# Order of VectorE's work at the seam between two graph layers: block 6's low part of the Q/K rows one pair earlier

## The chip, the cores and the metric

One core of a Trainium2 chip. The metric is device time in microseconds (us), as a median of several executions. Engines are called PE (TensorE), DVE (VectorE), ACT (ScalarE), POOL (GpSimd) and SP (SyncE, which here only issues DMAs).

## The reference

4096 nodes, 128 features. Two graph layers run over the same 4096x4096 0/1 matrix `adj`, each followed by a residual and a layer norm:

```
Wh = x @ W; e = leaky_relu(f1[:, None] + f2[None, :]) + 0.5 * cv[:, None]
x = layernorm(x + elu(softmax(where(adj > 0, e, -9e15)) @ Wh))
Qn, Kn = cos_normalize(x @ Wq.T), cos_normalize(x @ Wk.T)
att = softmax(where(adj > 0, Kn @ Qn.T, -9e15))
x = layernorm(x + 0.5 * (att @ x) + 0.5 * x)      # rows without an edge keep x
```

## The kernel before

**Blocks and units.** Rows go in eight blocks of 512. In each block the 4096 columns go in 16 units (pairs) of 256. Layer 1 computes weights on ACT and DVE and sums them on PE (line 568). A block's finish makes x1 (the layer's output rows), their transpose, Q and K rows, their norms, and the transposed Q/K in two fp16 parts: a high part (ACT, line 282) and a low part (DVE, `fin_dve_low`, line 449), which is what the high part leaves over. All of this for a block uses PSUM banks 2 and 3, called `QB`; the transposes of the next block's x1 go to bank 3 too (`E0`).

**Layer 2** makes for each unit: scores on PE (six matmuls, lines 1538 to 1540), an exp on ACT (line 1280), a cast to fp16 on DVE (line 1413, the high part), the rest of it on DVE (line 1417, the low part), and sums on PE (six matmuls, lines 1548 to 1550), which run three units behind the scores (`LAG_1`). ACT also seeds the score banks with the mask for the unit two ahead (line 583).

**The seam.** Layer 2's first 32 units, p = 0 to 31, run in an order written out by hand (`SEQ`), since Q/K of blocks 6 and 7 aren't there yet. Between them each engine has a list of what it does of layer 1's rest at which p. On DVE it is the dictionary `rest`: p gives (part, steps between cast and low part, steps behind the low part); a part is a generator, and a step runs it to its next yield. A step on a generator that has ended does nothing. `x1` is block 7's x1, `low` is block 6's low part, `norms` and `normed` are the norms of blocks 6 and 7, `low_last` is block 7's low part.

On PE, at p = 11, ahead of its scores:

```
if p == 11:
    pe.wait_ge(fin.qk_done, NB)
    fin_pe_x1t(pe, fin, NB - 1)
```

`fin.qk_done` is raised by `fin_dve_low`; `fin_pe_x1t` waits for `x1_ready` and transposes block 7's x1 into `E0`. At p = 12 PE makes block 7's Q and K rows (line 306). ACT makes block 6's high part at p = 9, ahead of the exp of p = 9; at p = 11 it copies the transposed x1 (line 254), keeps x1 and v (lines 258, 262), and at p = 13 squares Q and K (line 267).

**Mask data.** `adj` comes in chunks n of 512 rows by 1024 columns (four units): POOL issues two DMAs a chunk (`load`, line 506), SP then four transposing DMAs a chunk (`turn`, line 500) into the tile that ACT seeds from. POOL's order in layer 2 is written out:

```
fin_pool_norms(pool, fin, NB - 1)
for n in range(8, 15):
    load_more(n)
with pool.Fori(0, 4) as e:
    fin_pool_rstd(pool, last_norm, e)
```

`load_more(n)` waits until chunk n - 4 has been turned. So chunks 8 to 14 stand behind block 7's norms (line 295), and the root for layer 2's block 0 (line 289, `fin_pool_rstd`) stands behind chunk 14. DVE waits for that root in `finish_rows(0)`, between the cast and the low part of a unit of block 2. SP takes chunks strictly in order: `turn` waits for the chunk's load, and before it for the seeds that used the tile last.

Of the kernel before, what the change touches and what calls it, by code (L numbers as in the profile page):

```python
# [76 lines left out]
def build(nc, x, adj, cv, W, a, Wq, Wk, out, spread=SPREAD):  # L77
# [20 lines left out]
    with ctx:  # L98
# [219 lines left out]
        def fin_dve_x1(dve, f, e, ch):  # L318

            ch.begin(e)  # L320
            dve.wait_ge(f.ex_ready, e + 1)
            hf, yf = H[:, :, :].rearrange("p c f -> p (c f)"), Y[:, :, :].rearrange("p c f -> p (c f)")
            exf = EX[:, :, :].rearrange("p c f -> p (c f)")
            xb = XN[:, bass.ds(e * SUBS, SUBS), :].rearrange("p c f -> p (c f)")
            ch.step(nc.vector.scalar_tensor_tensor(out=hf, in0=hf, scalar=0.0, in1=xb, op0=ALU.max, op1=ALU.add))
            yield
            ch.wait()
            ch.step(nc.vector.scalar_tensor_tensor(out=yf, in0=exf, scalar=-1.0, in1=hf, op0=ALU.add, op1=ALU.add))
            yield
            ch.wait()  # L330
            yield from norm(dve, ch, f, e)
            nc.vector.nop().then_inc(f.x1_ready, 1)
            ch.end()
# [112 lines left out]
        def fin_dve_low(dve, f, e):  # L446

            dve.wait_ge(f.qk_high, e + 1)
            nc.vector.scalar_tensor_tensor(out=QK[:, 1:4:2, bass.ds(e * ROWS, ROWS)], in0=QB, scalar=QK_SCALE,
                                           in1=QK[:, 0:4:2, bass.ds(e * ROWS, ROWS)], op0=ALU.mult,  # L450
                                           op1=ALU.subtract).then_inc(f.qk_done, 1)
            yield
# [952 lines left out]
        def attention_dve(dve):  # L1405
# [57 lines left out]
            def last_block():  # L1463
# [33 lines left out]
                for c in range(2):  # L1497
# [8 lines left out]
            x1, low, normed = fin_dve_x1(dve, fin, NB - 1, xc), fin_dve_low(dve, fin, NB - 2), \  # L1506
                fin_dve_normed(dve, fin, NB - 1, qc)
            low_last, done = fin_dve_low(dve, fin, NB - 1), finish(0)
            rest = {0: [(head, 0, 9)], 2: [(norms, 1, 2)], 3: [(norms, 1, 1)], 4: [(norms, 9, 0), (x1, 0, 1)],
                    5: [(x1, 1, 2)], 6: [(x1, 2, 2)], 7: [(x1, 2, 2)], 8: [(x1, 2, 2)], 9: [(x1, 9, 0)],  # L1510
                    10: [(low, 1, 0)], 13: [(normed, 1, 2)], 14: [(normed, 1, 2)], 15: [(normed, 2, 2)],
                    16: [(normed, 9, 9)], 20: [(low_last, 1, 0)], 28: [(done, 2, 2)], 31: [(done, 1, 1)]}
            for p in range(2 * UN):
                unit(p, p % 4, p < 4, rest.get(p, ()))
# [109 lines left out]
        with nc.Block() as block:  # L1624
# [28 lines left out]
            @block.vector  # L1653
            def _(dve):
                wide = opening_dve(dve)
                with dve.If(wide < 1):
                    attention_dve(dve)
                with dve.Else():
                    general_dve(dve)
                    attention_dve(dve)  # L1660
# [31 lines left out]
```

## Time and profile before

| | |
|---|---|
| median of 3 runs | 665.74 us (663.1 to 666.33) |
| profiled execution | 666.06 us, its span 664.1 us |
| PE busy | 636.4 us (96%) |
| DVE busy | 525.9 us (79%) |
| ACT busy | 520.7 us (78%) |
| POOL busy | 131.1 us (20%) |
| mean granted TensorE clock | 0.993 |

The span runs from the first to the last instruction of the profiled execution; what lies around it is 1.96 us. The seam of the 32 hand-ordered units lies at about 301 to 395 us, layer 2's loop over the later blocks behind it. A matmul's end in the trace is modelled, so the step from one start to the next says more of PE's rate than a duration does.

### The profile page before, as it was taken

How to read it: one execution, taken by the hardware profiler on the slowest of the kernel's cores; microseconds unless marked ns; L12 is line 12 of the kernel's file. 1: busy time of each engine (PE TensorE's matmuls, PEld its weight loads, DVE VectorE, ACT ScalarE, POOL GpSimd, SP SyncE). 2: the span in 40 equal slices, each digit the busy share in tenths (PEclk: the TensorE clock that was granted, in tenths of full speed). 3: DMA queues.
4: the chain of work that ended last, by engine and by line, in shares of the span. 5: the costliest groups of instructions: out<-in, count | busy, mean ns of one | idle time of the engine just before them, and what ended most of it. 6: DMA issues, size and time to landing. Idle time of an engine off the chain costs nothing.

```text
span 664.1 us, 12636 instructions
## 1 busy us (share of the span) xinstructions
PE 636.4 (96%) x4194; PEld 441.9 (67%) x4194; DVE 525.9 (79%) x960; ACT 520.7 (78%) x754; POOL 131.1 (20%) x168
## 2 busy tenths in 40 slices
PE   6899999999999999999989989999999999999994
PEld 6599999999999999996444434444444444444442
DVE  4875957888888889897958758888877878778785
ACT  3594846787878787777969878988989889898883
POOL 3121114222222222210505012021111111101010
PEclk9999999999999999999989999999999999999998
DMA  6999999998989898977999999999898999942001
GB/s 145 104 87 106 94 76 108 106 96 88 95 90 97 88 98 87 98 86 108 88 127 97 126 89 112 118 121 117 98 104 116 103 112 109 95 87 41 16 0 36
DMA packets 142019, 62.54 MB, mean 94 GB/s; under 512 B 104736, under 2 KB 141984, under 8 KB 141984
## 3 DMA queue, kind: packets, MB, share of 16 engines
q0 software_dynamic: 34816, 33.56, 59.3%
q1 hardware_dynamic: 107168, 28.55, 28.1%
q8 instruction: 17, 0.28, 0.2%
q14 instruction: 18, 0.15, 0.1%
HBM read 136.53 MB, written 2.10 MB: 209 GB/s over the span
## 4 chain that ended last, share of the span: by engine, by line
PE 78%; SPq 6%; DVE 5%; DMA 4%; issue 3%; ACT 2%; POOL 1%; DVEq 0%; POOLq 0%; ACTq 0%
PE x_banks L568 31%; PE x_banks L1548 6%; PE x_banks L1549 6%; PE x_banks L1550 6%; PE t_banks L1538 6%; PE t_banks L1539 6%; PE t_banks L1540 6%; SPq L500 6%; DMA turned<-stage 3%; PE t_banks L980 2%; PE x_banks L306 2%; DMA stage<-in_adj_dram 1%; PE t_banks L938 1%; DVE work L1417 1%; DVE work L1413 1%
## 5 line engine op out<-in xcount | busy, mean ns | idle before, releaser
L568 PE MATMUL x_banks<-wh,work 128*128 128x129 f32 x2048 | 246.0, 277 | 2.6 <-DVE work L865 2.1
L568 PEld LDWEIGHTS x_banks<-wh,work 128*128 128x128 f32 x2048 | 236.2, 192 | 6.0 <-DVE work L865 3.3
L506 POOL DMA_DIRECT2D stage<-in_adj_dram x128 | 94.7, 742 | 324.9 <-DMA turned<-stage 270.2
L583 ACT ACTIVATE t_banks<-turned 128x1024 f32<-128x1024 uint8 x128 | 131.5, 1028 | 6.5 <-PE t_banks L576 1.6
L1538 PE MATMUL t_banks<-qk_t 128*128 (+1 forms) x256 | 97.6, 381 | 0.9 <-ACT t_banks L583 0.8
L1548 PE MATMUL x_banks<-work,v_parts 128*128 128x512 f16 x256 | 97.0, 379 | 0.5 <-DVE work L1417 0.5
L1539 PE MATMUL t_banks<-qk_t 128*128 (+1 forms) x256 | 97.4, 380 | 0.0
L1540 PE MATMUL t_banks<-qk_t 128*128 (+1 forms) x256 | 97.3, 380 | 0.0
L1549 PE MATMUL x_banks<-work,v_parts 128*128 128x512 f16 x256 | 97.0, 379 | 0.0
L1550 PE MATMUL x_banks<-work,v_parts 128*128 128x512 f16 x256 | 97.0, 379 | 0.0
L1280 ACT ACTIVATE work<-t_banks,p_shift 128x1024 f32<-128x1024 f32 x64 | 71.1, 1111 | 21.2 <-PE t_banks L1540 21.2
L722 ACT ACTIVATE ratio_more<-r_rows,col_factors 128x512 f32 (+1 forms) x128 | 85.1, 722 | 2.7 <-DVE work L865 2.7
L1280 ACT ACTIVATE ratio_more<-t_banks,p_shift 128x1024 f32<-128x1024 f32 x64 | 71.1, 1110 | 17.4 <-PE t_banks L1540 17.3
L722 ACT ACTIVATE work<-r_rows,col_factors 128x512 f32 (+1 forms) x128 | 82.9, 721 | 2.1 <-DVE work L865 1.6
L1417 DVE TENSOR_TENSOR work<-work 128x1024 f16<-128x1024 f32 x64 | 78.3, 1223 | 2.9 <-POOL rstd L289 1.2
L1417 DVE TENSOR_TENSOR work<-ratio_more,work 128x1024 f16<-128x1024 f32 x64 | 78.2, 1222 | 1.3
L1413 DVE CAST work<-work 128x1024 f16<-128x1024 f32 x64 | 44.8, 701 | 39.6 <-ACT work L1280 34.8
L1413 DVE CAST work<-ratio_more 128x1024 f16<-128x1024 f32 x64 | 44.6, 696 | 28.3 <-ACT ratio_more L1280 25.6
L865 DVE SCALAR_TENSOR_TENSOR work<-ratio_more,t_banks 128x1024 f32<-128x1024 f32 x36 | 43.9, 1221 | 19.5 <-ACT ratio_more L722 14.6
L865 DVE SCALAR_TENSOR_TENSOR work<-work,t_banks 128x1024 f32<-128x1024 f32 x36 | 43.4, 1219 | 13.2 <-PE t_banks L980 4.7
L289 POOL TENSOR_TENSOR rstd<-rstd,minus_half 128x4 f32<-128x4 f32 x15 | 18.9, 1262 | 150.7 <-DVEq L362 82.4
L1538 PEld LDWEIGHTS t_banks<-qk_t 128*128 128x128 f16 x256 | 25.1, 98 | 31.7 <-ACT t_banks L583 2.9
(157 smaller groups left out, 628.8 us busy)
## 6 DMA issues: line engine op xcount, KB each, us to landing
stage<-in_adj_dram POOLq DMA_DIRECT2D x128, 256.0 KB, 8.3
turned<-stage SPq DMA_TRANSPOSE x184, 5.5
x_rows<-in_x_dram SPq DMA_DIRECT2D x4, 512.0 KB, 5.9
out_dram<-y SPq DMA_DIRECT2D x7, 256.0 KB, 6.2
out_dram<-h_exp SPq DMA_DIRECT2D x2, 128.0 KB, 2.1
w_ext<-in_L_gnn_W_dram SPq DMA_DIRECT2D x1, 64.0 KB, 1.8
w_raw<-in_L_gnn_Wq_dram SPq DMA_DIRECT2D x1, 64.0 KB, 2.1
w_raw<-in_L_gnn_Wk_dram SPq DMA_DIRECT2D x1, 64.0 KB, 1.9
```

What stands on the lines that cost most here:

```text
L568: last = nc.tensor.matmul(ACC[:, c, 0:P + 1], WM[:, u % 4, i:i + P], V0[:, jt, :], start=(jt == 0 and c % 2 == 0), stop=(jt == NT - 1), sk ...
L583: return nc.scalar.activation(T[:, slot, :, :], turned(q, v), ACT.Copy, scale=MASK_DROP, bias=-MASK_DROP)
L722: last = nc.scalar.activation(R[u % 4][:, h * ROWS:(h + 1) * ROWS], RB[:, bass.ds(b * ROWS, ROWS)], ACT.Copy, scale=BD[:, 1, jt:jt + 1])
L1280: nc.scalar.activation(P32[ring], T[:, slot, :, :].rearrange("p h i -> p (h i)"), ACT.Exp, scale=1.0 / (QK_SCALE * QK_SCALE), bias=PB[:, 0 ...
L1413: nc.vector.tensor_copy(PH[:, slot, :], P32[slot]).then_inc(hi_done, 1)
L1417: nc.vector.tensor_tensor(PL[:, slot, :], P32[slot], PH[:, slot, :], ALU.subtract)\
L1538: nc.tensor.matmul(s, qhi, khi, start=False, stop=False, skip_group_check=True)
L1539: nc.tensor.matmul(s, qhi, klo, start=False, stop=False, skip_group_check=True)
L1540: last = nc.tensor.matmul(s, qlo, khi, start=False, stop=False, skip_group_check=True)
L1548: nc.tensor.matmul(X[:, k, :], VV[:, 0, jt, :], PH[:, slot, i], start=(jt == 0), stop=False)
L1549: nc.tensor.matmul(X[:, k, :], VV[:, 0, jt, :], PL[:, slot, i], start=False, stop=False)
L1550: last = nc.tensor.matmul(X[:, k, :], VV[:, 1, jt, :], PH[:, slot, i], start=False, stop=(jt == NT - 1))
```

## The change

In DVE's list for the seam, the entry for p = 10, which held only block 6's low part (`low`), is gone. The low part stands instead in the entry for p = 9 (the tenth unit), ahead of that entry's x1 part; both lie between the cast and the low part of unit 9.

```
-                    5: [(x1, 1, 2)], 6: [(x1, 2, 2)], 7: [(x1, 2, 2)], 8: [(x1, 2, 2)], 9: [(x1, 9, 0)],
-                    10: [(low, 1, 0)], 13: [(normed, 1, 2)], 14: [(normed, 1, 2)], 15: [(normed, 2, 2)],
+                    5: [(x1, 1, 2)], 6: [(x1, 2, 2)], 7: [(x1, 2, 2)], 8: [(x1, 2, 2)], 9: [(low, 1, 0), (x1, 9, 0)],
+                    13: [(normed, 1, 2)], 14: [(normed, 1, 2)], 15: [(normed, 2, 2)],
```

## Rows read from the trace of the kernel before

**Rows 1.** PE's waits over the span: us in total, times, longest.
```profile
PE x_banks L300 <- DVE qk_t L449: 3.7, 1, 3.7
...
PE x_banks L1548 <- DVE work L1417: 0.5, 1, 0.5
```

**Rows 2.** DVE's timeline: start, duration, line, operation, idle before and its releaser.
```profile
331.31 0.69 DVE L1413 CAST work<-work 128x1024 f16<-128x1024 f32 x1 [0.21 <-DVE y L412]
332.04 1.23 DVE L1417 TENSOR_TENSOR work<-work 128x1024 f16<-128x1024 f32 x1
333.18 0.69 DVE L1413 CAST work<-ratio_more 128x1024 f16<-128x1024 f32 x1
333.78 1.22 DVE L449 SCALAR_TENSOR_TENSOR qk_t<-x_banks,qk_t 128x1024 f16<-128x1024 f32 x1
```

**Rows 3.** PE's timeline around its longest wait of the seam.
```profile
330.98 0.38 PE L1550 MATMUL x_banks<-work,v_parts 128*128 128x512 f16 x1
335.06 1.11 PE L300 MATMUL x_banks<-ident,y 128*128 128x128 f32 x4 [3.69 <-DVE qk_t L449]
335.96 0.63 PE L1538 MATMUL t_banks<-qk_t 128*128 128x512 f16 x1
...
337.97 0.38 PE L1540 MATMUL t_banks<-qk_t 128*128 128x512 f16 x1
338.19 0.38 PE L1548 MATMUL x_banks<-work,v_parts 128*128 128x512 f16 x1
```

**Rows 4.** ACT's timeline of the same stretch.
```profile
327.48 1.01 ACT L282 ACTIVATE qk_t<-x_banks 128x1024 f16<-128x1024 f32 x1
...
336.21 0.59 ACT L254 COPY x_t<-x_banks 128x512 f32<-128x512 f32 x1 [3.56 <-PE x_banks L300]
...
338.39 1.11 ACT L1280 ACTIVATE ratio_more<-t_banks,p_shift 128x1024 f32<-128x1024 f32 x1 [0.55 <-PE t_banks L1540]
```

**Rows 5.** Stretches: length, PE busy, granted clock, DMA share, GB/s.
```profile
334.00:334.50 0.50, 0.00 (x0) 0.92 1.17 118
335.00:335.50 0.50, 0.44 (x2) 0.50 1.08 109
384.00:386.00 2.00, 0.83 (x6) 1.00 1.07 80
```

**Rows 6.** POOL's timeline: block 7's norms and the loads behind them.
```profile
350.14 2.18 POOL L295 TENSOR_TENSOR norms<-norms,minus_half 128x8 f32<-128x8 f32 x1 [19.82 <-DVEq L362]
352.29 4.82 POOL L506 DMA_DIRECT2D stage<-in_adj_dram  x6
```

**Rows 7.** Chain that ended last, 350 to 410 us: start, us, what.
```profile
368.84 5.72 SPq L500
...
390.30 12.01 DMA turned<-stage
...
404.54 1.04 POOL rstd L289
```

**Rows 8.** DVE's timeline, first unit behind that root.
```profile
405.60 1.23 DVE L1417 TENSOR_TENSOR work<-work 128x1024 f16<-128x1024 f32 x1 [1.23 <-POOL rstd L289]
```

**Rows 9.** SP's timeline: the last transposing DMA of chunk 7.
```profile
353.06 1.27 SPq L500 DMA_TRANSPOSE turned<-stage  x1
```

**Rows 10.** SP's waits, 345 to 362 us.
```profile
SPq L498 <- DMA stage<-in_adj_dram: 7.7, 1, 7.7
```

**Rows 11.** Stretches with the DMA share, columns as in rows 5.
```profile
350.80:354.00 3.20, 3.20 (x17) 1.00 0.53 98
354.00:362.00 8.00, 8.00 (x43) 1.00 1.07 92
```

**Rows 12.** DMA queues, 364 to 366 us: packets, MB, share of 16 engines.
```profile
q0 software_dynamic: 207, 0.21, 111.0%
```

**Rows 13.** DMA queues, 368 to 370 us.
```profile
q0 software_dynamic: 192, 0.18, 95.0%
q1 hardware_dynamic: 192, 0.05, 17.9%
```

## The prediction

> **What bounds the kernel now.** I read PE's waits first, then the timelines of PE, DVE and ACT around the longest one, then the chain of waits behind it, and last POOL, SP and the DMA queues on that chain. PE is busy 96% of the span, so only what keeps PE idle, or slow, sets the end. Its longest wait in the seam is one of 3.7 us: the transposes of block 7's x1 (line 300, unit p = 11) wait for DVE's low part of block 6 (line 449) [rows 1]. The timeline shows both ends: PE's last matmul before it starts at 330.98 and ends at 331.36, the low part ends at 333.78 + 1.22 = 335.00, and the transposes start at 335.06 [rows 2, 3]. When PE comes back its granted clock is 0.50, the lower of its two levels, 1.2 GHz; it fell inside the stretch 334.0 to 334.5, that is about 3.1 us after PE's last matmul [rows 5]. So the wait is paid twice: as idle time and as slow matmuls.
>
> The reader should then see a second thing. From 350 us on, the chain that ended last leaves PE. It goes through POOL's norms of block 7 (350.14), the loads queued behind them (352.29), SP's transposing DMAs, one of which takes 12.01 us to land, and back to POOL: the root for layer 2's block 0 starts only at 404.54 [rows 6, 7]. DVE waits 1.23 us for it [rows 8], and PE 0.5 us for DVE [rows 1]. PE was only 0.5 us ahead of that chain. Whatever PE gains in the seam it keeps only as far as this chain moves too.
>
> **The change part by part.**
>
> *Nothing is added or removed.* DVE does the same instructions. The low part moves from behind unit 10's cast to behind unit 9's cast. The x1 part listed with it is empty: counting x1's yields (16 steps; 1 at p = 4, 3 at p = 5, then 4 each at p = 6, 7, 8) the generator ends at p = 8, and the trace agrees, since unit 9's cast at 331.31 follows x1's last operation (line 412) after 0.21 us [rows 2]. So x1_ready is raised before 331.31 and moves by nothing.
>
> *When the low part can run.* It needs ACT's high part, which ended at 327.48 + 1.01 = 328.49 [rows 4], so it doesn't wait. It starts one cast behind 331.31, where a cast followed without a wait takes 333.78 − 333.18 = 0.60: at 331.91, and ends at 333.13 [rows 2]. That is 335.00 − 333.13 = 1.87 us earlier, which is the low part of unit 9 and the cast of unit 10 that no longer stand ahead of it.
>
> *PE's idle time.* The transposes start at 333.19: idle 1.83 us instead of 3.70. Gain 1.87.
>
> *PE's clock.* At the lower level the transposes take 335.96 − 335.06 = 0.90, so 0.45 at the full one; the six score matmuls take 338.19 − 335.96 = 2.23, against six of the full-level step 338.19 − 337.97 = 0.22, which is 1.32 [rows 3]. Together 0.45 + 0.91 = 1.36 us. Is it got back? PE would be idle 1.83 us, less than the 3.1 us after which the clock fell here. In 384 to 386 us PE is idle 1.17 us of 2.00 and the clock stays at 1.00 [rows 5]. 1.83 is nearer to that than to 3.1, so I take all 1.36; the bound on the other side is 0.
>
> PE's own sum: 1.87 + 1.36 = 3.23 us.
>
> *What is pushed back.* Unit 9's low part moves behind the 1.22 us low part and ends near 334.3 instead of 333.27; unit 10's cast moves by about 1.1 and its low part not at all, since the same work lies ahead of it. Sums of unit 9 are at p = 12 on PE. With the gain, PE gets there at about 333.19 + 0.45 + 1.32 (scores 11) + 1.32 (sums 8) + 1.7 (Q and K) + 1.32 (scores 12) = 339.3: 5 us of cover. ACT's exp 13 waits for unit 10's low part, which does not move. So these cost nothing; without the cover the price would be 1.1 us.
>
> *Is ACT next?* Behind the transposes ACT makes three copies and then exp 11: from 336.21 to 338.39 is 2.18, of which 0.55 is idle [rows 4]. With the transposes at full clock its copies start near 333.8 and exp 11 at 335.4, which is 0.3 behind the scores. PE needs nothing of exp 11 before scores 13 at about 340.6, whose bank ACT seeds at about 337.5. Cost nothing.
>
> *The loads.* POOL's norms, and with them the loads of chunks 8 to 10, move with PE by 3.23: the first load from 352.29 to about 349.1 [rows 6], its packets from 354.0 to 350.8. DMA is half idle there: the share is 0.53 in 350.8 to 354.0, against 1.07 behind [rows 11]. But the half that is used is chunk 7's transposing DMAs, whose issue PE does not move (SP issues them back to back, 1.27 us each, the last at 353.06 [rows 9]). So two bounds for how far the chain of loads moves. If the engines' share is what is limited, 3.2 x 0.53 / 1.07 = 1.6 us of work is only displaced, and the chain moves by 3.2 − 1.6 = 1.6. If the load stream costs only what a transposing DMA beside it takes, the price is smaller: the loads' queue moves 0.21 MB in 2 us alone and 0.18 beside transposing DMAs, 14% less [rows 12, 13]; one more such DMA lasts some 5 us beside loads (5.72 in one row [rows 7]), so one and a bit cost 0.7 to 0.9, and the chain moves by about 2.4. With no price at all it moves by 3.23. I take 2.4: the load stream is the row nearest to what happens, loads being the longer work of the two; 1.6 and 3.2 are the bounds.
>
> The Trainium skill's page "DMA: Bandwidth & Descriptors", section "Queues, rings and completion order", says that each DMA engine goes round the queues with work, a packet from one and then a packet from the next. Here the two queues have 192 packets each in 2 us [rows 13], so the trace agrees. By that rule the moved loads take turns with chunk 7's remaining transposing DMAs instead of following them, which speaks for less than the full gain; by it alone, with the share as the limit, the sum would be the 1.6 above, and the time about 664.1.
>
> *Where both meet.* The first unit of block 2 starts its sums at the later of PE's own arrival (0.5 us earlier than before's meeting point, and 3.23 more: 3.7) and the root (2.4). The root is later, so 2.4 us is what is kept. Behind it PE has no wait of that size that would give anything back: its wait list shows none.
>
> Against the profiled execution's 666.06 us the forecast is 663.66. The median of the three runs is 0.32 lower, 665.74, so 663.3 for the median.
>
> **Rivals.**
>
> *The chain moves whole.* The DMA engines have room between the bursts, and chunk 7's transposing DMAs are few. Then PE's own 3.23 is kept: 665.74 − 3.2 = 662.5. Against it: the last of chunk 7 already ran beside loads, and a second one will now.
>
> *The clock falls all the same.* For it: 1.83 us is longer than the idle time that I can show at full clock (1.17). Then PE keeps 1.87 of its own, the loads start 1.87 earlier, give back some 0.8, and 1.1 is left: 664.6.
>
> *Nothing arrives.* The chain of loads is set by something that doesn't move, such as the 12.01 us landing [rows 7] behind competing loads. Then the root stays at 404.54 and DVE's wait there grows from 1.23 to 4.5 us: 665.7.
>
> *Slower.* SP's queue. If chunk 7's last two transposing DMAs are each held at SP as long as the 5.72 us one, they cost 2 x (5.72 − 1.27) = 8.9 us. SP had waited 7.7 us for chunk 8's load [rows 10]; with the load 3.2 earlier only 4.5 of that is left. So chunk 8's turn would start 4.4 after the load's new landing, which is 1.2 later than before, and the root with it: 665.74 + 1.2 = 666.9. It decides only if the two lose more than 7.7 us together. Against it: SP's first two issues beside loads went at the quick rate, only later ones were held.
>
> **How the numbers follow.** Forecast 663.3: 0.45. Chain whole, 662.5: 0.23. Clock falls, 664.6: 0.14. Nothing arrives, 665.7: 0.12. Slower, 666.9: 0.06. A measurement of this kernel tells about 0.5%, 3.3 us, from no change, and the three runs before spread over 3.2 us themselves. The range 661.8 to 666.2 takes in the first four cases with some scatter; the likeliest one's own range is 662.5 to 664.1. Faster by over 0.5% means below 662.4: half of the second case and a quarter of the first, 0.24. Slower by over 0.5% means above 669.1, which even the slower case reaches only with scatter: 0.03. Within 0.5%: 0.73.
>
> **What the profile would show.** The low part about 0.6 us behind unit 9's cast; PE's wait at line 300 about 1.8 us; the granted clock 1.00 through it and score matmuls of unit 11 at 0.22 steps; POOL's norms about 3.2 us earlier; chunk 7's last transposing DMAs beside q0 traffic; POOL's root about 2.4 us earlier and DVE's wait for it about 2 us (1.23 + 3.23 − 2.4). The prediction is wrong if the clock falls, if the root moves by less than 1.6 or if DVE's wait is gone.

## The result and the profile after

The changed kernel takes 659.64 us (median of 7, 658.46 to 661.66) beside 663.89 us (662.91 to 667.88) of the kernel before: ratio 0.9925, 95% interval 0.9898 to 0.9953. That is 5.0 us of 665.74, between 3.1 and 6.8 (the two medians alone are 4.3 us apart). The ratios of this document leave out the few executions that lay over 1.5% above the fastest of the same kernel. The forecast was 663.3 with a range from 661.8, so the direction was right and the size too small: 2.4 us were forecast.

Two of PE's waits in the changed kernel, over the span:

```profile
PE x_banks L300 <- DVE qk_t L449: 1.8, 1, 1.8
...
PE x_banks L1557 <- ACT out_t L1288: 1.5, 1, 1.5
```

The wait of 3.7 us is one of 1.8. The second, for ACT's copy ahead of line 1557, is as long as it was. And the 0.5 us wait for DVE's low part behind the root [rows 1] is gone. DVE's and PE's timelines show the move:

```profile
327.76 0.69 DVE L1413 CAST work<-work 128x1024 f16<-128x1024 f32 x1 [0.21 <-DVE y L412]
328.37 1.22 DVE L449 SCALAR_TENSOR_TENSOR qk_t<-x_banks,qk_t 128x1024 f16<-128x1024 f32 x1
329.50 1.22 DVE L1417 TENSOR_TENSOR work<-work 128x1024 f16<-128x1024 f32 x1
```

```profile
329.64 0.66 PE L300 MATMUL x_banks<-ident,y 128*128 128x128 f32 x4 [1.84 <-DVE qk_t L449]
330.14 0.38 PE L1538 MATMUL t_banks<-qk_t 128*128 128x512 f16 x1
330.35 0.38 PE L1539 MATMUL t_banks<-qk_t 128*128 128x512 f16 x1
```

The low part now follows unit 9's cast by 0.6 us, where it stood two operations later [rows 2]. Measured from that cast, PE's transposes start at 1.88 us instead of 3.75. They take 0.50 us from start to the first score matmul instead of 0.90 [rows 3], and the score matmuls step by 0.21 to 0.22 instead of 0.43 (before, the first two start at 335.96 and 336.39, with the clock at 0.50). The granted clock (the column behind PE's count) stays at 1.00 through the wait and behind it:

```profile
327.40:329.40 2.00, 0.40 (x2) 1.00 1.12 113
329.40:332.40 3.00, 2.76 (x15) 1.00 1.14 116
```

POOL's timeline, from the loads of chunks 8 to 10 (the first line) to the root, and the DVE operation behind the root:

```profile
345.53 4.82 POOL L506 DMA_DIRECT2D stage<-in_adj_dram  x6
...
386.88 1.42 POOL L506 DMA_DIRECT2D stage<-in_adj_dram  x2 [0.55 <-DMA turned<-stage]
396.73 1.03 POOL L289 TENSOR_TENSOR rstd<-rstd,minus_half 128x4 f32<-128x4 f32 x1 [8.42 <-DVEq L1451]
```

```profile
397.79 1.22 DVE L1417 TENSOR_TENSOR work<-work 128x1024 f16<-128x1024 f32 x1 [0.18 <-POOL rstd L289]
```

Here is what the forecast missed. Chunk 14's load, behind which the root stands, goes at 386.88, and POOL then waits 8.42 us for DVE. Before, DVE waited 1.23 us for POOL [rows 8]. By the prediction's own list of signs ("if DVE's wait is gone") it is wrong. The chain that ended last says the same in one line: SP's queue, a long part of the chain in 350 to 400 us before [rows 7], has no share left (0%, over the whole span).

```profile
PE 87%; DVE 5%; ACT 4%; issue 3%; DMA 1%; SPq 0%; DVEq 0%; ACTq 0%
```

One more thing the two traces show must not be read as the change's: unit 9's cast starts at 327.76 here and at 331.31 before [rows 2], and the change does nothing before that cast. The changed kernel's span in three stretches, up to the seam's first cast, to unit 9's cast, and to the end:

```profile
0.00:300.36 300.36, 292.07 (x2585) 1.00 0.95 99
300.36:327.76 27.40, 27.19 (x133) 1.00 0.77 89
327.76:656.60 328.84, 315.14 (x1479) 0.99 0.81 92
```

### The profile page after: what moved, and what is told of

The parts are those of the page before. It is cut to its first block, busy times and chain, and to the rows that moved or that the text cites. A ratio compares the mean times of both kernels' runs of the same rounds, so it can differ in the third digit from the quotient of the medians.

```text
span 656.6 us, 12636 instructions
## 1 busy us (share of the span) xinstructions
PE 634.4 (97%) x4194; PEld 441.8 (67%) x4194; DVE 525.8 (80%) x960; ACT 520.2 (79%) x754; POOL 131.0 (20%) x168
## 4 chain that ended last, share of the span: by engine, by line
PE 87%; DVE 5%; ACT 4%; issue 3%; DMA 1%; SPq 0%; DVEq 0%; ACTq 0%
PE x_banks L568 32%; PE t_banks L1538 8%; PE t_banks L1540 8%; PE t_banks L1539 8%; PE x_banks L1550 7%; PE x_banks L1548 7%; PE x_banks L1549 7%; PE t_banks L980 2%; PE x_banks L306 2%; PE t_banks L938 1%; DVE work L1417 1%; PE x_banks L315 1%; PE x_banks L928 1%; PE x_banks L945 1%; DVE work L1413 1%
```

## The experiments

Each run left a trace, and times beside the kernel before on the same chip. The times scatter widely (the kernel before alone went from 661 to 675 us in its timed executions), so the traces, cut at unit 9's cast, tell more. "Clock" is what the lower clock cost in the seam: where unit 12's cast comes, measured from unit 9's, against 11.20 us (its place in the three traces of before's order of DVE's work in which the clock stayed up), less what the edit itself moves.

```
kernel                        first cast  unit 9 to end  PE idle L300  clock  DVE waits for root
before (four traces)
  first                         303.90       332.79         3.69       1.34        1.23
  second                        302.96       333.54         3.71       1.44        1.94
  third                         300.26       332.53         3.69       1.68        0.18
  fourth                        300.74       333.97         3.70       1.68        1.94
changed, first                  300.36       328.84         1.84       0           0.18
changed, again                  306.73       329.16         1.82       0           0.18
before, root early              300.92       332.68         3.69       1.68        0.19
changed, root early             304.72       329.06         1.82       0           0.18
before, zero matmuls            304.13       338.17         1.98       0           4.91
before, zero + root early       303.06       330.83         1.97       0           0.19
before, chunks 8, 9 ahead       305.23       330.97         3.69       0           0.19
before, low part behind         305.95       332.25         3.10       1.43        1.23
before, scores first            299.66       331.44         2.41       1.49        0.92
changed, scores first           300.74       327.65         0.53       0           0.18
```

From the seam's first cast to unit 9's it is 27.39 to 27.42 us in all fourteen. The first cast itself comes anywhere from 299.66 to 306.73 us, with and without the change; that is most of the scatter.

**The changed kernel again (no edit).**

> The changed kernel once more, timed beside the kernel before. Theory (seam only): PE gains 3.3 us by itself (idle 1.9 less, clock 1.4) and up to 0.5 us more where before's root for layer 2's block 0 was late, so a gain of 3.3 to 3.8 us. Rival (the chain of loads was late by more than 0.5 us in most of before's executions): a gain of 4.5 us or more, and it would be before that varies, not the changed kernel. Second rival (the 3.5 us that the two traces differ by ahead of the seam is of the change): DVE's cast of unit 9 starts near 327.8 us here and never there in a trace of before.

Measured: ratio 0.9923 (0.9893 to 0.9953), as in the first comparison. Its trace has unit 9's cast at 334.14, later than any trace of before: the 3.5 us ahead of the seam are chance, and the second rival falls. From that cast on it takes 329.16 us beside 328.84.

**The kernel before, three more traces (no edit).**

> The kernel before once more, for a second trace. Theory: PE's wait at the transposes of block 7's x1 is 3.7 us again and the clock falls again, as both are set by the order of DVE's work. What lies ahead of the seam (the cast of unit 9 at 331.3 in the first trace, 327.8 in that of the changed kernel) varies by itself: anything from 327.5 to 331.5. The wait for the root behind chunk 14 is open: 0 to 4 us.

> The kernel before, a third trace, for how its late root and its clock vary. Theory: 27.4 us from the seam's first cast to unit 9's cast, PE idle 3.7 us, the clock falls while PE is idle or just behind it, DVE waits 1 to 5 us for the root; the stretch up to the seam anywhere from 299.5 to 307 us.

> The kernel before, a fourth trace, with the same expectation as the third: if DVE's wait for the root is over 1 us in all four, the late root is a steady part of before's time; if it is missing in some, it comes by chance.

Measured: PE's idle time is 3.7 us in all four traces, and the clock fell in all four, but not at the same moment. In the first and second it fell while PE was idle (at 334.42 and 333.67 us), in the third and fourth only after PE was back. The third:

```profile
331.00:331.50 0.50, 0.09 (x1) 1.00 1.13 113
331.50:332.00 0.50, 0.50 (x5) 0.80 1.19 120
```

PE's last matmul before the wait ended some 4.1 us earlier there, 3.9 in the fourth trace and 3.3 in the second, against 3.1 in the first [rows 5]. The price follows from that: 1.68 us in the two where PE was at work for the whole slow stretch, and less by about half of the slow time that PE was still idle in the others (0.64 us idle in the first, 1.34; 0.44 in the second, 1.44). The root was late in three of four. So neither price is fixed: 1.34 to 1.68 us for the clock, and for the root a wait of DVE of 0.18 to 1.94 us, which PE feels less 0.75 us (1.23 gives 0.5 [rows 1], 1.94 gives 1.2).

**The root one chunk earlier.** POOL's list in both kernels:

```
-            for n in range(8, 15):
+            for n in range(8, 14):
                 load_more(n)
             with pool.Fori(0, 4) as e:
                 fin_pool_rstd(pool, last_norm, e)
-                for n in range(15, 19):
+                for n in range(14, 18):
                     load_more(n, e)
             fin_pool_rstd(pool, last_norm, 4)
+            load_more(30)
             load_more(31)
```

> The kernel before with POOL's root for each layer 2 block put one chunk earlier (ahead of chunk 14, 18, ...). Theory (the late root costs before only some 0.5 us): 0.3 to 0.8 us faster than before. Rival (the late root costs it more in unprofiled runs and makes its spread): 1 to 3 us faster, with a smaller spread than before's 663 to 668. PE's 3.7 us wait in the seam stays.

> The changed kernel with POOL's root one chunk earlier in the same way. Theory: the root isn't late any more in the changed kernel (POOL waited for DVE in its trace), so nothing within 0.5 us against the changed kernel; against the kernel before with the early root it is 3.3 us, PE's own part of the gain with the chain of loads taken out.

Measured: before with it 0.9969 (0.9934 to 1.0004) against before, the changed kernel with it 0.9913 (0.988 to 0.9945). The traces: the late root is gone from both, and from unit 9's cast to the end they take 332.68 and 329.06 us. The difference, 3.62 us, is PE's own gain without any root: the gate (the earlier low part, which ends PE's wait sooner), 1.87, and the clock, which cost 1.68 in that execution, together 3.55. On the changed kernel the edit does nothing (329.06 beside 328.84 and 329.16), since its root wasn't late. Whether it speeds up the kernel before stays open by the times, whose interval reaches 1.

**Eight zero matmuls in the gap.** The kernel before; the matmuls add zeros to unit 11's score bank (not shown: POOL sets `zero16` to zero at the kernel's start and raises `zero_ready`):

```
                 if p == 11:
+                    pe.wait_ge(zero_ready, 1)
+                    pe.wait_ge(seeded, 12)
+                    for _ in range(8):
+                        nc.tensor.matmul(T[:, 1, 0, :], zero16[:, :], QK[:, 2, 0:ROWS], start=False, stop=False,
+                                         skip_group_check=True)
                     pe.wait_ge(fin.qk_done, NB)
```

> The kernel before with eight matmuls of a zero matrix (8 x 0.216 = 1.7 us of PE work that adds zeros to unit 11's score bank) ahead of PE's wait at p = 11. They fit in the 3.7 us that PE is idle. Theory (the idle time is paid a second time in clock): idle is 1.9 us, the clock stays at the full level, score matmuls step by 0.22, and 1.3 to 1.4 us are gained against before. Rival (clock falls whatever stands in the gap, or what it costs is hidden): 0.

Measured: PE works longer, waits 1.98 us, starts the transposes at the same offset (3.74 us behind unit 9's cast, 3.75 before), and the score matmuls are at full step:

```profile
331.41 1.89 PE L1585 MATMUL t_banks<-qk_t,zero 128*128 128x512 f16 x8
335.27 0.66 PE L302 MATMUL x_banks<-ident,y 128*128 128x128 f32 x4 [1.98 <-DVE qk_t L451]
335.77 0.38 PE L1541 MATMUL t_banks<-qk_t 128*128 128x512 f16 x1
335.98 0.38 PE L1542 MATMUL t_banks<-qk_t 128*128 128x512 f16 x1
```

Unit 12's cast comes 1.34 us earlier than in the first trace of before. So the clock's price is one of its own beside the gate's. The times can neither show nor deny it: 0.9982 (0.9946 to 1.0019) is 1.2 us less than before, about what the clock alone gives, but the interval reaches past 1. The profiled execution was the longest of its twelve, 671.68 us, and its trace shows where such a gain can go:

```profile
PE x_banks L1551 <- DVE work L1420: 4.2, 1, 4.2
```

```profile
408.14 1.22 DVE L1420 TENSOR_TENSOR work<-work 128x1024 f16<-128x1024 f32 x1 [4.91 <-POOL rstd L291]
```

This is my rival "nothing arrives" in one execution, and it cost more than that rival allowed for: block 7's norms came 1.35 us earlier and the root 2.3 us later (75.55 us behind unit 9's cast instead of 73.23). The wait was long enough for the clock to fall a second time, at 408.46 us. PE came back at 409.51 and its next matmuls stepped by 0.43 again, up to 415.02, which is some 2.8 us more. Wait and clock, 4.2 + 2.8, are nearly all of the 7.3 us by which this stretch (338.17) is longer than the next experiment's (330.83), where the root is early.

**Zero matmuls and the early root together.**

> The kernel before with the eight zero matmuls ahead of PE's wait and POOL's root one chunk earlier: clock kept, late root taken out, idle gate unchanged. From unit 9's cast to the end the traces so far give 332.7 with the early root alone (clock penalty in it 1.7) and 329.1 for the changed kernel. Theory (what is left against the changed kernel is only the gate, 1.87): 331.0 +- 0.2 us. Rival (the zero matmuls cost something of their own): 331.5 or more.

Measured: 330.83 us from unit 9's cast to the end, where 331.0 was expected; timed 0.9985 (0.9955 to 1.0015), whose interval holds both no change and the 2.4 us that the traces show against the mean of before. Against the changed kernel's 329.06 with the early root, 1.77 us are left, and the gate alone is 1.87. The sum of PE's own part closes.

**The low part one place further down.** In DVE's list for p = 9: `(low, 0, 1)` instead of `(low, 1, 0)`, from `before`:

> Low part of block 6 at p = 9 too, but behind unit 9's low part instead of ahead of it: half of the move. The gate is 0.7 us earlier than before (unit 10's cast alone no longer ahead of it) and not 1.9: idle about 3.05 us. Theory: 0.7 us faster if the clock still falls, 2.1 if it doesn't; an idle of 3.05 is just below the 3.1 after which it fell, so I expect that either can be, 0.7 being likelier.

Measured: ratio 0.9965 (0.9934 to 0.9997). PE idle 3.10 us, and the clock fell 2.6 us after PE's last matmul had ended (at 333.40):

```profile
335.50:336.00 0.50, 0.00 (x0) 1.00 1.25 129
336.00:336.50 0.50, 0.01 (x1) 0.53 1.11 113
```

Half the move gives a third of the gate (0.60 us) and none of the clock: 332.25 us from unit 9's cast to the end, against a mean of 333.21 of the four before and 329.00 of the change.

**Unit 11's scores ahead of the wait.** PE's `rest(11)` goes behind `scores` of p = 11:

```
                 scores(b, u, p, p % 2)
+                if p == 11:
+                    pe.wait_ge(fin.qk_done, NB)
+                    fin_pe_x1t(pe, fin, NB - 1)
```

> The changed kernel, and PE makes the scores of unit 11 ahead of the wait and the transposes of block 7's x1 instead of behind them (1.3 us of work moved into 1.8 us of idle). Theory (what is left of the wait is still paid one to one): 1.3 us faster than the changed kernel, PE idle 0.5 us. Rival (ACT, or the chain of loads, is next): less than 0.5 us faster, with a wait of PE for exp or seed, or DVE waiting for the root.

> The kernel before with unit 11's scores ahead of the wait on PE in the same way: PE idle 2.4 us instead of 3.7. Theory: 1.3 us of idle saved and the clock kept, 1.4 more: 2.7 faster than before. Rival (the clock still falls at 2.4 us idle): 1.3 or less.

Measured, on the changed kernel: ratio 0.9925 (0.9891 to 0.9959) against before. The times can't tell it from the changed kernel, the trace can: PE's wait is 0.53 us, unit 12's cast comes 8.04 us behind unit 9's instead of 9.34, and the stretch to the end is 327.65 us, 1.2 to 1.5 less than the changed kernel's two traces. No wait of PE or DVE took its place:

```profile
PE x_banks L1557 <- ACT out_t L1288: 1.5, 1, 1.5
PE t_banks L1538 <- ACT t_banks L583: 0.6, 2, 0.4
PE x_banks L300 <- DVE qk_t L449: 0.5, 1, 0.5
```

On the kernel before: ratio 0.995 (0.9917 to 0.9983), the idle time 2.41 us, and the clock fell in it, at about 330.45, 2.05 us after PE's last matmul had ended (328.40). I had expected it to be kept:

```profile
330.00:330.50 0.50, 0.00 (x0) 0.95 1.17 118
331.00:331.50 0.50, 0.50 (x3) 0.50 1.04 105
```

**Chunks 8 and 9 ahead of the norms.** The kernel before, POOL only (chunk 8's first load and chunk 14's in its timeline are below):

```
+            for n in range(8, 10):
+                load_more(n)
             fin_pool_norms(pool, fin, NB - 1)
-            for n in range(8, 15):
+            for n in range(10, 15):
                 load_more(n)
```

> The kernel before with the loads of chunks 8 and 9 ahead of block 7's norms in POOL's order, so that they start as soon as chunks 4 and 5 are turned. Theory A (my prediction's: the chain of loads ends earlier by part of what it starts earlier): the root is not late, DVE's wait for it under 0.3 us, tail from unit 9's cast to the end 332.3. Theory B (what decides when chunk 14's load goes is how loads and transposing DMAs fall among each other, not when the first load starts): the root can be late by anything from 0 to 5 us, and chunk 11's and 14's loads move by several us in either direction.

Measured: ratio 0.999 (0.9958 to 1.0023). The root isn't late, as theory A has it, but neither is it in one of the four traces of before. What tells the theories apart is how far chunk 14's load moves for how far chunk 8's does:

```profile
344.77 1.43 POOL L506 DMA_DIRECT2D stage<-in_adj_dram  x2 [13.13 <-DMA turned<-stage]
...
398.98 1.43 POOL L506 DMA_DIRECT2D stage<-in_adj_dram  x2 [14.57 <-DMA turned<-stage]
```

Measured from unit 9's cast (332.63 here), chunk 8's load goes 8.8 us earlier than in the first trace of before and chunk 14's 5.2 earlier (66.4 against 402.88 − 331.31 = 71.6). In the changed kernel it is 3.2 and 12.5 (59.1), with the zero matmuls 1.3 earlier and 2.5 later (74.1). One can't be worked out from the other: theory B holds. The stretch to the end is 330.97 us where theory A had 332.3; the clock, below, makes up the difference.

This trace has a second result. PE is idle 3.69 us, as before, and here the clock does not fall:

```profile
332.70:336.40 3.70, 0.02 (x1) 1.00 1.13 115
336.40:339.40 3.00, 3.00 (x16) 1.00 1.14 114
```

## Why the prediction was too small

*The gate, 1.87 us: right.* 3.75 − 1.88 = 1.87 in the traces. That x1's part of the entry is empty was right too: line 449 follows the cast, line 1417 follows line 449, with nothing between.

*The clock, 1.36 us: right in kind, a little small.* It stayed up through this wait in every trace with an idle time under 2 us (six of them). The 1.17 us of idle that I leaned on [rows 5] were cut out of a longer wait by the window: the wait for ACT ahead of line 1557 is 1.5 us long, at full clock. That made the step to 1.83 smaller than I thought. What before pays is 1.34, 1.44, 1.68 and 1.68 in its four traces, 1.54 on average. The zero matmuls show that this price is separate from the gate's.

*What is pushed back, and ACT: right.* Nothing of PE or ACT waits for the later low part of unit 9; PE behind the transposes is continuous.

*The loads, and "where both meet": this is the step that failed.* I took the chain from block 7's norms over loads and transposing DMAs to the root as a rope that shortens by 2.4 us, and kept only the smaller of that and PE's own gain. In the changed kernel the root is no longer behind the loads at all: chunk 14's load went 12.5 us earlier, and POOL waited for DVE. The forecast's arithmetic of displaced DMA work (0.8 us, for 3.2 earlier) answers a question about the total, while the root hangs on when one chunk's last transposing DMA lands. The four of chunk 10, for which chunk 14's load waits, were issued at 382.24 to 390.30 us before and took 12.0 to 17.7 us to land; in the changed kernel they were issued at 376.43 to 383.75 and took 2.6 to 8.4. The last of each, from the DMA views of the kernel before and of the changed one (us from issue to landing):

```profile
turned<-stage SPq DMA_TRANSPOSE x1, 12.0
```

```profile
turned<-stage SPq DMA_TRANSPOSE x1, 2.6
```

How this came about can be followed chunk by chunk, as the load of chunk n waits for the turn of chunk n − 4. Chunk 11's load, before and then in the changed kernel, and chunk 12's in the changed one:

```profile
362.81 1.60 POOL L506 DMA_DIRECT2D stage<-in_adj_dram  x2 [5.70 <-DMA turned<-stage]
```

```profile
369.02 1.58 POOL L506 DMA_DIRECT2D stage<-in_adj_dram  x2 [18.68 <-DMA turned<-stage]
372.36 1.42 POOL L506 DMA_DIRECT2D stage<-in_adj_dram  x2 [1.76 <-DMA turned<-stage]
```

Measured from unit 9's cast, the first loads go 3.2 us earlier and so lie beside all four transposing DMAs of chunk 7, which take 8.7 to 17.7 us to land; before, three took 2.5 and the last 9.2. Chunk 11's load thereby goes 9.8 us later. That puts it, at 41.3, behind the issue of all four of chunk 8's transposing DMAs (29.1 to 38.6), whose last three land in 5.5 to 7.1 us instead of 11.8 to 16.4, and chunk 12's load goes 5.3 us earlier, chunk 13's 2.6 later and chunk 14's 12.5 earlier. I had put the price of the overlap on the stream of loads; it fell on chunk 7's transposing DMAs, and PE didn't feel it. This is the order of events in the two traces; no run changed one link of it alone.

So nothing capped the gain. The cost of the late root in before, 0.5 us in the profiled execution, came on top: 0.5, 1.2, 0 and 1.2 in four traces, 0.7 on average.

The sum as it should have been: 1.87 + 1.54 + 0.7 = 4.1 us. From unit 9's cast to the end the four traces of before take 333.21 us on average, the two of the changed kernel 329.00: 4.2 us, 0.63% of 665.74. The timed 5.0 (3.1 to 6.8) holds it. What the timed value has above it is within its interval and in line with the opening's scatter; a part of it can't be excluded from the root, since more of the unprofiled executions may have a later one. That isn't shown.

*The rivals.* "The chain moves whole" came nearest and was still bounded by 3.2, as it left out that before's own lateness goes with it. "The clock falls all the same" did not happen, but with the bound that I gave it (1.83 us of idle against 1.17 seen) it was a fair doubt: it fell at 2.41. "Nothing arrives" did not happen to the change, and did to the zero matmuls, whose root came later. "Slower" had half of its condition: chunk 7's last transposing DMAs ran beside the loads and landed late. But SP was not held: it issued them 1.3, 1.4 and 2.6 us apart, not 5.72, and chunk 8's first one 29.1 us behind unit 9's cast instead of 30.8. (The chance of being faster by over 0.5% should have read 0.23, by its own two terms.)

*Open.* The order of the loads is not free chance. It takes the changed kernel's form (chunk 12's load 44.1 to 44.7 us behind unit 9's cast) in all four traces whose norms start 14.3 to 15.6 us behind that cast, all of them of the changed kernel, two with a further edit, and keeps before's form (48.0 to 50.0) in all seven with POOL's order of before up to chunk 12 and norms at 17.7 or later. At 17.5 the two traces with zero matmuls differ, 48.4 and 46.3. So the late root went with the earlier start of the loads; where between 15.6 and 17.7 the order turns, and how long each transposing DMA takes to land, was not settled. Nor do two traces of the changed kernel with no late root (0.18 us each) prove that it never is late.

## What to carry to other kernels

When a transfer chain and an engine's own chain meet in one wait, don't subtract the one from the other to the tenth of a microsecond: take PE's own gain as the forecast, and the chain as a chance with a price on either side. A wait of a few microseconds on PE is worth more than its length, as the matmuls behind it can run at half the clock; shortening it below 2 us got both back here, half the move got only a part of the idle time. And cut traces at the last point that the change can't touch: 7 us of scatter lay ahead of it, which came in before the seam, as the stretch from its first cast was the same within 0.03 us. Behind it two traces of the changed kernel agreed to 0.3 us, though the two executions lay 6.8 us apart (658.46 and 665.25).

## What the runs showed of the hardware

The clock's fall isn't fixed by the length of the idle time. At 3.7 us it fell in five traces of six, in three of them only after PE had been back for 0.2, 0.4 and 0.7 us, and in one not at all. At 4.16 us (the late root of the zero matmuls), 3.10 and 2.41 us it fell (one trace each), at 1.98 us and less never (six traces). The level fell between 2.05 and 4.35 us after the end of PE's last matmul. The Trainium skill's page "TensorE: Matmul & The Clock Gate", section "Part 1: The HAM clock gate", says of the clock's rise that its moment differs from run to run with the same kernel. Here the same is seen of its fall: 3.1, 3.3, 4.1 and 3.9 us in four traces of the kernel before. One fall in the seam cost 1.34 to 1.68 us, the least where most of the slow time was still idle.

A transposing DMA took 2.5 us to land (chunk 7's first three in the kernel before, issued ahead of the loads) and 8.7 to 17.7 us beside the loads of three chunks (chunk 7's four in the changed kernel).
